# Reordered preparation ahead of the first cross attention: identity, columns, hats, values, query and folds

**Profile.** One profiled execution on the slowest core, in us unless ns is written; L12 is line 12 of the kernel. 1 busy time (PEld: TensorE's weight loads), 2 busy tenths in 40 slices (PEclk: granted clock), 3 DMA queues, 4 the chain that ended last, 5 costly groups with the idle time before them and its releaser, 6 DMA issues.

```text
span 183.0 us, 4088 instructions; the slowest of 8 cores (177.9 to 183.0 us)
## 1 busy us (share of the span) xinstructions
PE 167.5 (92%) x1679; PEld 105.6 (58%) x1679; DVE 107.0 (58%) x299; ACT 69.0 (38%) x121; POOL 35.0 (19%) x55
## 2 busy tenths in 40 slices
PE   7889989998999999997989999999997899998993
PEld 2435566665765656863644566655634564665662
DVE  5899559995144223465449988033745589891132
ACT  3255543764701220403212466903032223668200
POOL 7246569100000202034000000001354100000010
PEclk9999999999997569999999999999999999999999
DMA  5997789991000000596000000000049800000000
GB/s 129 271 295 249 165 185 192 314 287 66 5 0 0 0 0 4 148 220 136 4 2 0 0 4 4 4 0 0 0 114 218 176 1 4 0 4 0 4 0 6
DMA packets 4617, 14.68 MB, mean 80 GB/s; under 512 B 834, under 2 KB 1074, under 8 KB 4211
## 3 DMA queue, kind: packets, MB, share of 16 engines
q1 hardware_dynamic: 4052, 13.49, 28.8%
q10 hardware_dynamic: 436, 0.56, 1.2%
q0 software_dynamic: 112, 0.38, 1.0%
HBM read 7.49 MB, written 0.03 MB: 41 GB/s over the span
## 4 chain that ended last, share of the span: by engine, by line
PE 65%; DVE 15%; DMA 8%; ACT 5%; issue 3%; SPq 2%; POOL 1%; ACTq 0%; POOLq 0%
PE ps L740 9%; PE ps L664 8%; DMA w_sb<-weights 8%; DVE max_sb L671 8%; PE ps L263 6%; PE ps L714 6%; PE ps L474 4%; PE ps L483 3%; PE ps L619 2%; ACT prob_sb L724 2%; PE ps L759 2%; PE ps L988 1%; PE ps L993 1%; PE ps L1269 1%; PE ps L1277 1%
## 5 line engine op out<-in xcount | busy, mean ns | idle before, releaser
L671 DVE TENSOR_REDUCE max_sb<-ps 112x1 f32<-112x500 f32 x72 | 44.5, 673 | 3.7 <-PE ps L664 3.3
L724 ACT ACTIVATE prob_sb<-ps 125x896 f32<-125x896 f32 x36 | 32.6, 912 | 10.1 <-PE ps L714 10.0
L664 PE MATMUL ps<-kstack,qstack 98*112 98x500 bf16 x72 | 29.0, 403 | 1.8 <-DVE max_sb L671 0.9
L263 PE MATMUL ps<-const_sb 128*128 128x512 bf16 x87 | 27.2, 387 | 0.0
L714 PEld LDWEIGHTS ps<-qstack,kstack 98*128 98x128 bf16 x288 | 20.1, 102 | 7.2 <-issue 1.7
L714 PE MATMUL ps<-qstack,kstack 98*128 98x112 bf16 x288 | 24.1, 213 | 0.1
L409 POOL TENSOR_TENSOR ln_rstd<-ln_ve,minus_half 56x1 f32<-56x1 f32 x8 | 4.4, 549 | 99.0 <-DVE ln_ve L402 99.0
L740 PE MATMUL ps<-prob_sb,val_sb 125*32 125x112 f32 x576 | 21.3, 264 | 1.6 <-issue 0.7
L740 PEld LDWEIGHTS ps<-prob_sb,val_sb 125*32 125x32 f32 x576 | 13.2, 109 | 4.4 <-issue 2.1
L545 POOL TENSOR_TENSOR part_sb<-rest_sb,part_sb 128x500 bf16<-128x500 f32 x9 | 10.2, 1137 | 28.4 <-DVE part_sb L540 26.7
L664 PEld LDWEIGHTS ps<-kstack,qstack 98*112 98x112 bf16 x72 | 9.2, 127 | 11.3 <-issue 4.8
(11 more groups left out here) (225 smaller groups left out, 239.8 us busy)
## 6 DMA issues: line engine op xcount, KB each, us to landing
kstack<-part_sb SPq DMA_DIRECT2D x12, 375.0 KB, 5.7
w_sb<-weights SPq DMA_DIRECT2D x1, 1475.0 KB, 14.8
w_sb<-weights SPq DMA_DIRECT2D x1, 1408.0 KB, 13.4
w_sb<-weights SPq DMA_DIRECT2D x1, 1153.5 KB, 11.1
kstack<-part_sb SPq DMA_DIRECT2D x10, 93.8 KB, 2.3
kstack<-part_sb SPq DMA_DIRECT2D x5, 187.5 KB, 4.1
w_sb<-weights SPq DMA_DIRECT2D x1, 896.0 KB, 8.8
nat_sb<-ctx_nat SPq DMA_DIRECT2D x3, 256.0 KB, 6.1
```

What stands on the lines that cost most here:

```text
L263: pe.matmul(ps[:, bank, :], busy[:, 0:D], busy[:, 0:512], start=True, stop=True)
L664: pe.matmul(ps[0:QB, RINGS + i % 2, 0:KB], self.queries(p), kstack[:, self.u, p, j * KB:(j + 1) * KB], start=True, stop=True).then_inc(max ...
L671: dve.tensor_reduce(max_sb[:, p, j:j + 1], ps[0:QB, RINGS + i % 2, 0:KB], AX.X, ALU.max).then_inc(max_kept, 1)
L724: act.activation(prob_sb[0:CK, n % 3, :, :].rearrange("p (a c) k -> p a (c k)", a=2), ps[0:CK, C + 2 * (n % 2):C + 2 * (n % 2) + 2, 0:2 * ...
```

**Starting point.**

| what (slowest core) | us |
|---|---|
| profiled execution / span | 184.95 / 183.0 |
| TensorE, VectorE, ScalarE, GpSimd busy | 167.5, 107.0, 69.0, 35.0 |
| 17 warming products at the start | 1.20 to 7.39 |
| the four column products (8 passes) | 8.54, 0.95 long |
| columns added on VectorE, end | 9.90 |
| turned context copied on ScalarE, group 0, start | 9.93 |
| weights with the anchor's columns landed | 18.62 |
| query copies into `qstack`, last end | 23.67 |
| first score product | 24.71 |
| granted TensorE clock, 0 to 52 us | 1.00 |

**Reference program.**

```python
h  = (x - mean(x)) / sqrt(var(x) + 1e-5)                 # the same for the 1500 context rows
ss = silu(cond) @ W_ss + b_ss                            # one set for x, one for the context
xq, xkv = (1 + scale) * h + bias
q  = (xq @ Wq + bq)                                      # 56 rows, 16 heads of 8
k, v = split(xkv @ Wkv + bkv)                            # 1500 rows
out = softmax(q k^T / sqrt(8)) v
x  = x + out @ Wp + bp
```

**Modification.** The constants come in two transfers, the identity first and ahead of the first weights; x is loaded behind the first SyncE weights. TensorE makes the columns first, then turns group 0, and makes values 0 directly behind keys 0 and values 1 behind the query's turn. The query product comes ahead of the folds. Chunks 2 and 3 of each group's hats are made by ScalarE, with a shift that GpSimd works out. The low parts of the first range of keys move from GpSimd's DMA queue to SyncE's.

```diff
-    start=17, mods=7, hats=1, turned=1,
+    start=17, cols=4, mods=4, hats=0, turned=0,
...
-    own_bank = {"L0.T1": C + 3, "L0.K1": C + 1, "L0.V2": OUT, ...
+    own_bank = {"L0.T1": C + 3, "L0.K1": C + 1, "L0.V0": C, "L0.V2": OUT, ...
...
+            def gpsimd_rates(self, pool, j):
+                p, cols = self.s["pool"], slice(j * CJ, (j + 1) * CJ)
+                pool.wait_ge(stats_made, 2 * j + 2)
+                p.done(pool.tensor_scalar(ctx_less[:, cols], ctx_mv[:, cols, 0], -1.0, None, ALU.mult), f"less{j}")
+                self.s["dve"].wait(pool, f"eps{j}")
+                p.step(pool, pool.tensor_tensor(ctx_rstd[:, 0, cols], ctx_ve[:, 0, cols], minus_half[0:CK, cols], ALU.pow), f"rate{j}")
+                p.done(pool.tensor_tensor(ctx_shift[:, cols], ctx_less[:, cols], ctx_rstd[:, 0, cols], ALU.mult), f"shift{j}")
+
+            def scalar_hats(self, act, j):
+                act.wait_ge(loaded_nat[j], 16)
+                self.s["pool"].wait(act, f"shift{j}")
+                for i in range(j * CJ + CJ // 2, (j + 1) * CJ):
+                    last = act.activation(hat_sb[:, i, :], nat_sb[0:CK, i, :], ACT.Identity, bias=ctx_shift[:, i:i + 1],
+                                          scale=ctx_rstd[:, 0, i:i + 1])
+                self.s["act"].done(last, f"hat{j}")
...
 def _(sp):
                 sp.dma_start(nat_sb[:, j * CJ:(j + 1) * CJ, :], ctx_nat[:, j * CJ:(j + 1) * CJ, :]).then_inc(loaded_nat[j], 16)
-                if j == 0:
-                    sp.dma_start(x_sb[:, :], x_in).then_inc(loaded_x, 16)
             load_weights(sp, 1)
+            sp.dma_start(x_sb[:, :], x_in).then_inc(loaded_x, 16)
...
-            keys0.sync(sp, range(2))
+            for i in range(len(keys0.ranges)):
+                for part in range(3 if i == 0 else 2):
+                    keys0.part_made(sp, part)
+                    keys0.sync_stack(sp, i, part)
...
 def _(pool):
-            keys0.sync(pool, range(2, 3))
+            for i in (1, 2):
+                keys0.part_made(pool, 2)
+                keys0.sync_stack(pool, i, 2)
...
 def _(pe):
             pe.wait_ge(loaded_consts, 16)
+            mods0.tensor_cols(pe)
+            for _ in range(WARM["cols"]):
+                pe.matmul(ps[:, C + 2, :], zeros[:, 0:D], zeros[:, 0:512], start=True, stop=True)
             keys0.tensor_turn(pe, 0)
-            mods0.tensor_cols(pe)
+            pe.wait_ge(loaded_masks, 16)
             keep_warm(pe, "mods", C + 2)
             keys0.tensor_keys(pe, 0)
+            keys0.tensor_values(pe, range(CJ))
             keep_warm(pe, "hats", C + 2)
...
             norm0.tensor(pe)
+            keys0.tensor_values(pe, range(CJ, 2 * CJ))
+            keys0.s["act"].wait(pe, "V0")
+            cross0.tensor_query(pe, norm0)
             refine.tensor_folds(pe, ("wa", "wb"))
-            cross0.tensor_query(pe, norm0)
 
             clear["dve"].wait(pe, "out")
             refine.tensor_anchor(pe)
-            keys0.tensor_values(pe, range(CJ))
             refine.fold["act"].wait(pe, "wb")
             cross0.tensor_places(pe)
-            keys0.tensor_values(pe, range(CJ, 2 * CJ))
...
 def _(act):
             act.dma_start(col_sb[:, :], columns).then_inc(loaded_cols, 16)
+            act.dma_start(const_sb[:, 0:MASKS_AT], consts[:, 0:MASKS_AT]).then_inc(loaded_consts, 16)
             load_weights(act, 0)
-            act.dma_start(const_sb[:, :], consts).then_inc(loaded_consts, 16)
+            act.dma_start(const_sb[:, MASKS_AT:], consts[:, MASKS_AT:]).then_inc(loaded_masks, 16)
...
             for part, (first, end, step) in enumerate(SLOTS_OF_QUERY_PART):
+                if part == 2:
+                    keys0.scalar_hats(act, 0)
...
-            clear["act"].done(act.copy(ident_b[:, :], ident), "ident")
             mods0.s["dve"].wait(act, "plus")
             keys0.scalar_turned(act, 0)
+            clear["act"].done(act.copy(ident_b[:, :], ident), "ident")
+            keys0.scalar_hats(act, 1)
             keys0.scalar_keys(act, 0)
+            keys0.scalar_hats(act, 2)
             keys0.scalar_turned(act, 1)
             keys0.scalar_turned(act, 2)
             keys0.scalar_keys(act, 1)
+            clear["pool"].wait(act, "vone0")
+            keys0.scalar_values(act, 0)
             keys0.scalar_keys(act, 2)
             norm0.scalar_turned(act, mod("L0", "scale_q"), mod("L0", "shift_q"))
+            keys0.scalar_values(act, 1)
             refine.scalar_output_folds(act)
+            cross0.scalar_queries(act)
             refine.scalar_anchor(act)
-            clear["pool"].wait(act, "vone0")
-            keys0.scalar_values(act, 0)
-            cross0.scalar_queries(act)
-            keys0.scalar_values(act, 1)
...
 def _(dve):
             def hats(j):
-                for i in range(j * CJ, (j + 1) * CJ):
+                for i in range(j * CJ, j * CJ + CJ // 2):
...
+            mods0.vector_cols(dve)
             hats(0)
             statistics(1)
-            mods0.vector_cols(dve)
             statistics(2)
             hats(1)
             hats(2)
```

More of the change, by code:

```diff
@@ L110 @@
 K_COLS = _k
+MASKS_AT = K_AT["own"][0]
 RANGES = {"L0": [(0, 2), (2, 4), (4, 8)], "L2": [(0, 8)], "L3": [(0, 8)]}
@@ L181, in pixart_program @@
         ctx_less = sb("ctx_less", [CK, NC])
+        ctx_shift = sb("ctx_shift", [CK, NC])
         hat_sb = sb("hat_sb", [CK, NC, D])
@@ L282, in pixart_program @@
         loaded_lead = sem("lead_biases_loaded")
+        loaded_masks = sem("masks_loaded")
         loaded_nat = [sem(f"context_loaded{j}") for j in range(NJ)]
@@ L305, in fill_use @@
             fill_uses.append((name, released_by, step))
-        own_bank = {"L0.T1": C + 3, "L0.K1": C + 1, "L0.V2": OUT, "L2.cols": MIX, "L2.gates": OUT, "L1.qk": C, "L1.fa": C + 1,
+        own_bank = {"L0.T1": C + 3, "L0.K1": C + 1, "L0.V0": C, "L0.V2": OUT, "L2.cols": MIX, "L2.gates": OUT, "L1.qk": C, "L1.fa": C + 1,
                     "L1.fb": C + 2, "L1.wa": C + 3, "L1.wb": C + 2, "L2.V2": C + 1, "L3.V2": C + 1}
@@ L431, in pixart_program @@
         class Keys:
-            STEPS = {"L0": dict(pe="T0 K0 T1 T2 K1 K2 V0 V1 V2", act="T0 hi0 T1 T2 hi1 hi2 V0 V1 V2",
+            STEPS = {"L0": dict(pe="T0 K0 V0 T1 T2 K1 K2 V1 V2", act="hat0 T0 hat1 hi0 hat2 T1 T2 hi1 V0 hi2 V1 V2",
                                 dve="eps0 hat0 eps1 eps2 hat1 hat2 rest0 mid0 rest1 mid1 rest2 mid2",
-                                pool="rate0 rate1 rate2 lo0 lo1 lo2"),
+                                pool="less0 rate0 shift0 less1 rate1 shift1 less2 rate2 shift2 lo0 lo1 lo2"),
                      "L2": dict(pe="T0 T1 T2 K0 K1 K2 V0 V1 V2", act="hi0 hi1 hi2 V0 V1 V2",
-                                dve="eps centre T0 T1 T2 rest0 mid0 rest1 mid1 rest2 mid2", pool="rate hat0 hat1 hat2 lo0 lo1 lo2"),
+                                dve="eps T0 T1 T2 rest0 mid0 rest1 mid1 rest2 mid2", pool="rate hat0 hat1 hat2 lo0 lo1 lo2"),
                      "L3": dict(pe="K0 K1 K2 V0 V1 V2", act="hi0 hi1 hi2 V0 V1 V2",
@@ L460, in tensor_turn @@
                 to = fill_wait(pe, f"{self.layer}.T{j}")
-                self.s["dve" if self.layer == "L0" else "pool"].wait(pe, f"hat{j}")
+                if self.layer == "L0":
+                    self.s["dve"].wait(pe, f"hat{j}")
+                    self.s["act"].wait(pe, f"hat{j}")
+                else:
+                    self.s["pool"].wait(pe, f"hat{j}")
                 for c in range(CJ):
@@ L498, in gpsimd_hats @@
             def gpsimd_hats(self, pool):
-                self.s["dve"].wait(pool, "centre")
                 self.s["pool"].wait(pool, "rate")
@@ L1312, in pixart_program @@
         keys3 = Keys("L3", 2, "L3_kv_w", RANGES["L3"])
-        order = (["L0.T0", "L0.cols", "L0.K0", "L0.T2", "L0.K2"] + ["L0.V0", "L0.V1"] +
+        order = (["L0.T0", "L0.cols", "L0.K0", "L0.T2", "L0.K2"] + ["L0.V1"] +
                  ["L2.T0", "L2.T1", "L2.T2", "L2.K0", "L2.K1", "L2.K2", "L2.V0", "L2.V1",
@@ L1369, in _ @@
             for j in range(NJ):
[L1370 to L1373, removed]
+                keys0.gpsimd_rates(pool, j)
             norm0.gpsimd(pool)
@@ L1636, in beside_norm0 @@
                 keys2.s["dve"].done(dve.tensor_scalar(ctx_ve[:, 1, :], ctx_mv[:, :, 1], 1e-6, None, ALU.add), "eps")
-                keys2.s["dve"].done(dve.tensor_scalar(ctx_less[:, :], ctx_mv[:, :, 0], -1.0, None, ALU.mult), "centre")
                 keys0.vector_split(dve, 0)
```

**After the run.** The edit cost 2.0% of the run time.

The changed kernel takes 187.47 us (median of 4 runs, 186.72 to 189.43) against 184.3 us of the kernel before on the same chip. The ratio is 1.0197, with a 95% interval of 1.0122 to 1.0272: slower, by 1.2 to 2.7%. The profiled execution took 186.72 us (before: 184.95), its slowest core's span is 184.3 us, and the other spans are 180.4 to 184.0 us.

What follows compares the result with a forecast made beforehand. The start of the first cross attention was taken to wait for query copies, stacked keys and, last, values 1. Moving the values, against a later start, summed to about -0.3 us: 184.1 us, range 182.2 to 186.0.

Steps and rivals of the forecast that it cites:

- The columns were to start when the warming products end: Start of TensorE's work: columns go first, from 7.39 us, and take 0.95 us.
- a first turn near 9.3 us: Group 0's turn, behind columns, VectorE's additions (about 0.4 us) and half the hats (about 0.55), instead of 8.09 us.
- The statistics were to slip: Statistics of groups 1 and 2, behind the later first turn: about 1 us later.
- the last key part by 0.8 us: End of the last key part, 17.02 us before the change: some 0.8 us later.
- The terms from the last key part to the query copies: Turn 0.3, values 1 1.1, query 0.3, folds 1.6, anchor 1.7, selection 1.5, copies 0.6: end near 24.2 us.
- Without the values at most about 1.0 us was to be had: Before the first score product (24.71 us): moving values 0 and 1 away gains at most that, query copies being done at 23.67.
- The low keys of the first pairs, behind SyncE's row of transfers: Last low keys, moved from GpSimd's queue behind five other SyncE transfers: land near 24.4 us.
- The rest was to stay unchanged: Everything outside the first 25 us: no change, with the sum about -0.3 us.
- The way named for a slower outcome: SyncE's longer row of key transfers lands the first pairs 2 us later: 186.3 us; slower by over 1% had chance 0.14.

Runs made afterwards that it cites:

- back half alone: Kernel before with only the order of values, query and folds changed and the first pairs' low keys on SyncE's queue: 185.14 us, ratio 1.004.

**Why the prediction was wrong.**

Predicted were 184.1 us and no change by 1%; measured were 187.47 us against 184.3 us, a ratio of 1.0197.

The main cause: the columns now stand ahead of the first turn in TensorE's list and ahead of hats and statistics in VectorE's, and they do not come sooner than before. They wait for the first weights, which on the profiled core land at 8.5 us instead of 5.6; on the median of the cores the columns start at 8.7 us, against 8.8 us in the kernel before, where the first turn and the statistics of group 1 came ahead of them. So VectorE is idle for 3.72 us, the first turn starts at 10.60 us instead of 8.09, the last key part ends at 19.38 us instead of 17.02, and the first score product starts at 27.06 us instead of 24.71 on the profiled core. With only the identity's transfer, the place of x, the columns' place and the hats changed, the first score product came 1.7 us later than before on the median of the cores; with only the order of values, query and folds and the key queue changed, 0.35 us later, and the time's ratio was 1.004 (0.9977 to 1.0103). Cores that kept the full clock show the same in their whole span: 180.0 us with the whole change against 178.4 and 177.9 us before (two sets of executions), 179.2 and 178.0 us with the first and the second part alone, against 177.9 us. This makes 1.6 to 2.1 of the 3.2 us; the rest goes with a lower granted clock on the slowest cores.

- The columns were to start when the warming products end, at 7.39 us. This step failed first. They started at 8.61 us, because the weights took 6.8 us to land against 4.4 us before. The prediction counted only the warming products ahead of them and left out that the weights now go behind the identity. That is a part of the delay: with the weights put back ahead of the identity they landed near 7.2 us, still not at 5.6, and the columns then waited for the identity until 7.7 us. The prediction named a first turn near 9.3 us; it came at 10.60 us.
- The statistics were to slip by about 1 us and the last key part by 0.8 us. Right in kind, far too small in size. By the prediction's own sum, with the hats done near 9.3 us, the statistics of group 1 would have begun 1.4 us late; they began at 10.46 us instead of 7.86, and the last key part slipped by 2.36 us. The size follows from the columns, 1.2 us later than assumed, and from the statistics' place behind them. With VectorE's list alone put back, the way from the columns to the query product fell from 11.2 to 9.9 us on the five cores whose clock did not fall on it, against 9.3 to 9.5 us in the kernel before, and cores at full clock took 178.7 us instead of 180.0.
- The terms from the last key part to the query copies (turn, values 1, query, folds, anchor, selection, copies) were added up wrongly. They make 7.1 us, so that from 17.8 us they end at 24.9 us and not at 24.2, and by the prediction's own terms nothing was gained. The terms themselves were good: in the changed kernel this work took 7.0 us, from 18.47 to 25.50 us. It started 0.9 us ahead of the end of the last key part, and so did not start "from there".
- Without the values at most about 1.0 us was to be had, down to the end of the query copies. The bound left out the keys. In the kernel before they landed 0.1 to 0.9 us ahead of the end of the values' copy, by core, so less than that was to be had; with the values moved and nothing ahead of them changed, the query copies ended at 23.3 us on a core with full clock, but the first score product waited for the keys until 24.79 us, against 24.6 to 25.1 us before.
- The low keys of the first pairs, behind SyncE's row of transfers, were to land near 24.4 us. They landed near 26.9 us, as the last key part they hang on was 1.6 us later than the prediction had it and the transfer took 4.2 us. Putting them back on GpSimd's queue did not help (first score product 27.3 us, ratio 1.0218); they take 4.2 us there too. The Trainium skill's page "DMA: Bandwidth & Descriptors" says in its section "Issuing engines are not separate DMA queues" that another issuing engine saves only issue time, and this pair of runs agrees, with 4.2 us on either.
- The rest was to stay unchanged. Not quite. Behind the first score product the cores lost another 0.7 us on their mean in the profiled execution, with a mean granted clock of 0.977 against 0.986. Waits in the preparation go with it: on one core TensorE was idle for 2.32 us ahead of the first score product, and the clock then was 0.58 for 3.6 us. How much of the lower clock is due to the change, and how much would differ in another execution, stays open.
- The way named for a slower outcome was that SyncE's longer row of transfers lands the keys of the first pairs 2 us late, at 186.3 us. They did land 2.5 us later than forecast, and the time was 187.47 us, but the cause was late key parts and not that row. That this way points to the right side is luck.

What stays open as well: which part of the 0.5 us that remain after VectorE's list is put back belongs to the hats on ScalarE, and what makes the first weights late beyond the identity. Untested, too, is a rival for the lower clock: the change also leaves out two single products that keep the clock up between the turns. In the profiled execution of the part with the values and the query, which leaves them out, the clock fell on six of eight cores in the first 32 us; of the part with the columns, which keeps them, on two. No run put them back alone.

**What to carry to other kernels.**

A transfer that is brought forward can put another one back (here the identity ahead of the first weights, about 1.3 of the 2.9 us by which they came late): before the order is changed, write down which product needs which transfer, and move the work that comes first together with what it needs. An engine works its list in order, so work that waits for a transfer must not stand ahead of work whose data are there; here that cost 3.7 us of idle time on VectorE and 1.3 us on the way to the query, as the kernel with VectorE's old order shows. And before work is moved off the end of a stage, look for the wait that ends next: here the keys landed 0.1 to 0.9 us ahead of it, and the move brought nothing but a longer idle time of TensorE there (about 2 us instead of 0.7).

On a program whose time is that of the slowest of eight cores, look also at the cores that kept the full clock. VectorE's old order alone left the time at 187.85 us, yet those cores fell from 180.0 to 178.7 us.

**What the runs showed of the hardware.**

Transfers of 93.8 KB from on-chip memory to on-chip memory landed 2.2 us after their issue when they were early in the row of key transfers (the one issued at 22.02 us after the change), but 4.2 us after it for the next, issued at 22.66 us, with GpSimd's transfer of the same size issued at 22.57 us; on GpSimd's queue the low keys took 4.2 us too, and 3.6 to 4.2 us by core in the kernel before. What makes the difference was not tested.

The 256 KB of first weights, issued at 1.2 to 1.7 us, landed after 3.9 to 5.2 us on the eight cores of the kernel before, after 6.6 to 7.3 us with the change, and after 5.3 to 6.8 us when they went ahead of the identity again.

Where the granted clock fell to half in the first 32 us, TensorE had mostly been idle for 1 to 3.6 us a little earlier. The clock there was below full on none of eight cores before, on three after, on six in the kernels with the back half alone and with the low keys' queue put back. Such idle times stood without a fall too: in the kernel before they went up to 1.9 us ahead of the first turn.
